# Third attention of a four-layer chain: the masked score and its negated row maximum made by one VectorE instruction a head

## What was changed

The whole-tile addition (128x512) and the whole-tile maximum are replaced by four instructions a tile, one a head on 128x128. Each writes the negated sum of score and band and, as an accumulated minimum, the negated maximum. ScalarE's exponential takes the negated score back with `scale=-1.0`, and waits for its head where it waited for the tile. TensorE waits for the fourth head's read of the tile two before. The first attention (L1690) has the same instruction on other shapes.

```diff
-    "scores_read": [("n0_sr", HEADS), ("n2_sr", T)],
-    "row_maxima": [("n1_nmx", HEADS), ("n2_nmx", T), ("n3_nmx", T)],
+    "scores_read": [("n0_sr", HEADS), ("n2_sr", T * NH4)],
+    "row_maxima": [("n1_nmx", HEADS), ("n3_nmx", T)],
...
-                    act.wait_ge(*at("n2_nmx", s + 1))
                     for h in range(NH4):
+                        act.wait_ge(*at("n2_sr", NH4 * s + h + 1))
                         v = pS[:, s % 4, P * h:P * h + P]
-                        act.activation(v, v, ACT.Exp, bias=nmx[:, s, h:h + 1]).then_inc(S("n2_p"), 1)
+                        act.activation(v, v, ACT.Exp, bias=nmx[:, s, h:h + 1], scale=-1.0).then_inc(S("n2_p"), 1)
...
-                        pe.wait_ge(*at("n2_sr", s - 1))
+                        pe.wait_ge(*at("n2_sr", NH4 * (s - 1)))
...
-                    v = pS[:, s % 4, :].rearrange("p (h k) -> p h k", h=NH4)
-                    dve.tensor_tensor(v, ps[:, s % 2, :].rearrange("p (h k) -> p h k", h=NH4),
-                                      band[:, :].unsqueeze(1).broadcast_to([P, NH4, P]), ALU.add).then_inc(S("n2_sr"), 1)
-                    dve.wait_ge(*at("n2_sr", s + 1))
-                    dve.tensor_reduce(nmx[:, s, 0:NH4], v, AX.X, ALU.max, negate=True).then_inc(S("n2_nmx"), 1)
+                    for h in range(NH4):
+                        dve.tensor_tensor_reduce(pS[:, s % 4, P * h:P * h + P], ps[:, s % 2, P * h:P * h + P], band[:, :],
+                                                 -1.0, FMAX, ALU.add, ALU.min, nmx[:, s, h:h + 1]).then_inc(S("n2_sr"), 1)
```

## The program it belongs to

```python
xw = x.reshape(-1, WIN, C)                      # WIN = 128
qkv = (xw @ Wqkv).reshape(Bw, WIN, 3, HEADS, HEAD_DIM)
...
attn = jnp.einsum('bhid,bhjd->bhij', q, k) * SCALE
attn = attn + _band_mask(WIN, RADIUS)[None, None]   # 0 in the band of 33 columns, else -inf
attn = jax.nn.softmax(attn, axis=-1)
out = jnp.einsum('bhij,bhjd->bhid', attn, v)
...
out = out @ Wproj + bproj
```

## The kernel as it stood

| | |
|---|---|
| median of 3 runs | 535.54 us (535.5 to 537.57) |
| span of the profiled execution | 539.7 us |
| PE busy | 482.6 us (89%) |
| DVE busy | 313.4 us (58%) |
| ACT busy | 243.4 us (45%) |
| POOL busy | 132.9 us (25%) |
| chain that ended last | PE 75%, DVE 14%, ACT 4%, issue 3% |
| L1827 and L1830 in that chain | 1% each |

### One profiled run, no edit

How to read it: one execution, slowest core, us unless ns; L and a number is a source line. 1 busy time by engine, 2 the same in 40 slices (tenths; PEclk the granted TensorE clock), 3 DMA queues, 4 the chain that set the end, 5 groups by cost and what they waited for, 6 DMA issues and landing times.

```text
span 539.7 us, 9856 instructions
## 1 busy us (share of the span) xinstructions
PE 482.6 (89%) x3723; PEld 360.1 (67%) x3723; DVE 313.4 (58%) x830; ACT 243.4 (45%) x473; POOL 132.9 (25%) x187
## 2 busy tenths in 40 slices
PE   4988999795999999975886899999999999979994
PEld 3276676433677677763575789999998444567983
DVE  3858787478856668828366742233216531367367
ACT  0838877173355555640263495444440223310630
POOL 7622236004413323213331321112003300021000
PEclk9999999799799999997799699999999958979998
DMA  8000000000000000034000001111112000000001
GB/s 292 4 2 2 1 2 1 1 2 1 1 1 2 1 1 2 2 130 182 2 1 2 19 1 41 40 39 40 40 40 58 1 0 0 2 0 0 2 1 39
DMA packets 4680, 13.49 MB, mean 25 GB/s; under 512 B 466, under 2 KB 1562, under 8 KB 4250
## 3 DMA queue, kind: packets, MB, share of 16 engines
q1 hardware_dynamic: 4634, 12.86, 7.0%
HBM read 12.34 MB, written 0.52 MB: 24 GB/s over the span
## 4 chain that ended last, share of the span: by engine, by line
PE 75%; DVE 14%; ACT 4%; issue 3%; POOL 2%; DMA 1%; DVEq 1%; POOLq 0%; ACTq 0%
PE ps L933 68%; PE ps L1076 3%; DVE tabs L1568 2%; PE ps L943 2%; DVE st L1552 1%; PE ps L1056 1%; POOL rstd L463 1%; DVE arena L1690 1%; DMA xT<-in_xT_dram 1%; DVE oK L1666 1%; ACT arena L812 1%; DVE nmx L1830 1%; DVE arena L1827 1%; DVEq L1716 1%; PE ps L1047 1%
## 5 line engine op out<-in xcount | busy, mean ns | idle before, releaser
L933 PE MATMUL ps<-kr,qr 128*128 128x512 f32 (+3 forms) x328 | 92.8, 399 | 6.1 <-DVE kr L1717 2.4
L933 PEld LDWEIGHTS ps<-kr,qr 128*128 128x128 f32 x328 | 61.1, 193 | 22.8 <-issue 6.5
L847 ACT ACTIVATE arena<-ps,first 128x512 f32<-128x512 f32 x64 | 42.6, 689 | 38.5 <-PE ps L933 38.5
L933 PEld LDWEIGHTS ps<-fw,arena 128*128 128x128 f32 x512 | 58.3, 192 | 0.6
L933 PE MATMUL ps<-fw,arena 128*128 128x128 f32 x512 | 58.3, 275 | 0.0
L1786 DVE TENSOR_REDUCE nmx<-ps 128x1 f32<-128x512 f32 x64 | 43.8, 686 | 22.2 <-PE ps L933 21.7
L799 ACT ACTIVATE pT<-ps 128x512 f32<-128x512 f32 x64 | 38.3, 598 | 39.9 <-PE ps L933 39.3
L1905 DVE SCALAR_TENSOR_TENSOR aK<-ps,cw,aK 128x128 f32<-128x128 f32 x64 | 18.0, 344 | 63.4 <-PE ps L933 63.4
L463 POOL TENSOR_TENSOR rstd<-ve,nhalf 128x4 f32<-128x4 f32 x14 | 14.2, 1016 | 102.2 <-DVE ve L1561 102.1
L933 PE MATMUL ps<-kr 128*128 128x512 f32 x76 | 37.4, 582 | 1.0 <-ACT kr L910 1.0
L1690 DVE CUSTOM_DVE_ANT_0 arena<-ps,tabs 128x320 f32<-128x320 f32 (+1 forms) x64 | 28.8, 459 | 14.7 <-PE ps L933 14.7
(11 more groups left out here) (311 smaller groups left out, 937.2 us busy)
## 6 DMA issues: line engine op xcount, KB each, us to landing
fw<-in_m_w_dram SPq DMA_DIRECT2D x2, 2048.0 KB, 10.3
fw<-in_m_w_dram SPq DMA_DIRECT2D x16, 256.0 KB, 3.0
convw<-in_convw_dram SPq DMA_DIRECT2D x1, 1600.0 KB, 10.5
rows<-in_rows_dram SPq DMA_DIRECT2D x1, 584.0 KB, 6.1
xT<-in_xT_dram SPq DMA_DIRECT2D x1, 512.0 KB, 3.6
out_dram<-aK SPq DMA_DIRECT2D x2, 256.0 KB, 2.3
w<-in_w_dram SPq DMA_DIRECT2D x1, 448.0 KB, 6.9
late<-in_late_dram SPq DMA_DIRECT2D x1, 360.0 KB, 10.9
```

Source lines behind the costliest of these rows:

```text
L847: act.activation(hid(e)[:, c // 2, HALF * (c % 2):HALF * (c % 2) + HALF], ps[:, c % 4, :], func, bias=col("L2_ffn_b1", FC * e + c // 2)).t ...
L933: return pe.matmul(dst, lhsT, rhs, start=start, stop=stop, skip_group_check=True)
```

## Measured

Change in run time: -1.1%.

| | before | with the change |
|---|---|---|
| median of 17 runs each | 539.6 us (535.46 to 547.74) | 531.39 us (529.94 to 542.82) |
| ratio | 1 | 0.9888, 95% interval 0.9861 to 0.9915 |
| span of the profiled execution | 539.7 us | 529.2 us |
| DVE busy | 313.4 us | 310.4 us |
| PE busy | 482.6 us | 473.0 us |

Two later comparisons of the same pair gave 0.9921 (0.9885 to 0.9957) and 0.9912 (0.9874 to 0.9951). The kernel is faster by 0.8 to 1.1%, that is by 4.3 to 6.0 us. Even the fastest executions lie 4.2 to 5.5 us apart (535.46 and 529.94 us, later 535.04 and 530.78, 534.97 and 530.81). Single executions of one kernel lie several us apart, with different granted TensorE clocks in their records, so that a median here is of all executions and a ratio leaves out those more than 1.5% above their kernel's fastest.

What follows compares the result with a forecast made beforehand. It took the third attention's chain from scores through VectorE and exponentials to ScalarE's copy, for which TensorE waits, as the bound; 1.1 + 1.4 + 0.3 = 2.8 us, taken as 2.6, gave 532.9 us, range 531.6 to 534.7.

Steps and rivals of the forecast that it cites:

- the mechanism: Third attention: TensorE waits for ScalarE's copy behind four exponentials, which wait for both VectorE instructions; first exponential could start 1.1 us earlier.
- within 0.5%: Outcome class for the whole kernel's time, given chance 0.52, against 0.44 for faster and 0.04 for slower by over 0.5%.
- The fill: Start of the third attention: twelve exponentials in a row begin 1.1 us earlier, freeing the first values product by about 1.1 us.
- The laps in the full pipeline: Third attention: TensorE's 0.74 and 0.66 us waits for ScalarE's copy vanish, 1.4 us, plus about 0.3 us of smaller gaps.
- waits on GpSimd or on order within an engine: Third attention: some of the 2.8 us gain comes back as such waits, so 2.6 us was taken.
- The instruction's cost: Fused VectorE instruction at 128 columns: one start every 0.22 us, four heads in about 0.9 us where the pair took 1.4.
- My strongest way to a slower kernel: Fixed cost near 0.39 us at 128 columns holds VectorE 1.6 us a tile, giving about 537 us; slower by over 0.5%: 0.04.
- what follows should shift with it: Work after the third attention depends on that stage's end and should move earlier with it.

## Review

### Why the prediction had the mechanism right and the size too small

The main cause: TensorE waited for copies out of PSUM (at the start of the pipeline that of the turned probabilities, in its laps that of the turned output) that ScalarE, in its own order, made only behind the exponentials of later tiles, and these waited for both of VectorE's whole-tile instructions. The change let the first exponential start 0.34 us after the first masked score began instead of 1.45 us, the copies came in time, and the third attention became 3.45 us shorter (23.78 us from its first masked score to its last addition, 27.23 before). Moving the copies ahead of the exponentials, with VectorE's work left as it was, brought 3.21 us by the fifth turn of an output, up to which the change brought all of its 3.45, and a ratio of 0.9927. Keeping the four new instructions but letting ScalarE wait for the whole tile kept 1.74 us of the 3.45.

- I forecast a gain of 2.6 us, so 532.9 us, with 531.6 as the low end. The first median was 531.39 us, just below that, later ones 534.55 and 531.85. The likeliest class was "within 0.5%" (0.52 against 0.44), and the ratio was 0.9888, later 0.9921 and 0.9912: faster by more than 0.5%. The mechanism held, the sum was too small.
- That the time itself came within 1.5 us of the forecast is in part luck. I took the 2.6 us off 535.54 us, the median of three executions, but the median of seventeen was 539.6 us. From there the forecast would have been 537.0 us, 5.6 us above what was measured: the change gave 4.3 to 6.0 us, 1.7 to 2.3 times the forecast.
- In the stage the forecast was 0.85 us short, in three terms (0.30, 0.35 and 0.2 us; this point and the two below). The fill, from the first masked score to the first turn of an output, was put at 1.1 us and gave 1.40. The exponentials began 1.11 us earlier, as forecast, but the twelve in a row also took 3.62 us instead of 3.92, because 0.3 us of that time had been waits for the second and third tile's maxima. A profile row that merges twelve instructions hides such waits.
- The laps in the full pipeline were put at 1.7 us (two waits of TensorE for ScalarE's copy, 0.74 and 0.66 us, and 0.3 us for all smaller gaps) and gave 2.05. A third wait of the same kind, 0.51 us before the turn at 282.63, was in the same view of the kernel before. The three make 1.91 us.
- I took 0.2 us off for waits on GpSimd or on order within an engine. None appeared: the laps after are 2.34, 2.55 and 2.56 us, and the chain that ended last stays on TensorE through them.
- The instruction's cost was read rightly from another stage: from 0.31 us between starts at 224 columns I took 0.22 us at 128, and it is 0.21. My strongest way to a slower kernel was a fixed cost that keeps 128 columns near 0.39 us each; they last 0.28 to 0.29 us and start 0.21 us apart. The four with their last read take 0.94 us, and one addition and one maximum over the whole tile took 1.41. The Trainium skill (VectorE: DVE Perf Modes, the section on the TRN2 errata) gives (N+151)/0.96 ns for an fp32 tensor_tensor, 291 ns at 128 columns, and says that many small tiles pay the fixed part each time. Four one after the other, without overlap, would take 1.16 us by that page, which is an estimate. The trace agrees on the duration of one and not on the sum.
- The step "what follows should shift with it" holds at full clock: the first 64 expert matmuls in a row came 3.25 us earlier (318.95 for 322.20), which is the 3.45 us less the 0.23 us by which the stage began later. It leaves out the granted clock. The first pair of traces differs by another 7.24 us in the last attention, where TensorE ran 17.1 us at half clock (1.2 GHz) in the one and none in the other, busy in both. The other two traces of the unchanged kernel lack that stretch, and both traces of the changed kernel with ScalarE's copies put first have it, so it is not bound to the kernel before. The rest of the 4.3 to 6.0 us, 0.8 to 2.6 us beyond the stage, I can only ascribe to clock; whether the change makes the half clock rarer stays open. Even the fastest executions, 4.2 to 5.5 us apart, differ by more than the stage gave. Useless VectorE work behind the stage of the changed kernel, 3.56 us of it, raised the median by 9 to 12 us, and 1.40 us of it by 4.2, a hint that the timing of the later stages matters.

### What to carry to other kernels

When an engine in a software pipeline does several kinds of work in one step, ask which of them the bottleneck waits for next, and put that first: here the order alone was worth nearly as much as the cheaper instruction (3.21 us and 3.45), and both together little more than either (4.14). In the rows, sum every wait of the bottleneck that names the same releaser, and check merged rows for waits inside them. When two profiled spans differ by more than the stage that was changed, compare the granted clock by windows and take more traces before calling the rest a gain.

### What the runs showed of the hardware

A fused VectorE instruction with an accumulated minimum on 128x128 (fp32) lasts 0.28 to 0.29 us and is followed by a read of the accumulator of 0.08 us, which overlaps the next instruction: the starts are 0.21 us apart, and 0.31 us at 224 columns. TensorE's granted clock fell to half for about 17 us in the middle of the last attention in 7 of 14 traces, though TensorE was busy for 5.9 us in front of it in the trace looked at (425.04 to 430.9 us) and all through it, and that attention took 53.55 us with it for 46.31 without. Executions of the unchanged kernel spread over 12 us (535.46 to 547.74 in the first comparison), more than three times what the changed stage gave.
